# A linear-attention layer with a butterfly FFN: output stores issued behind the spreading of reciprocals instead of ahead of it

## The chip, the cores and the metric

The kernel runs on one core of a Trainium2 chip. The metric is the device time of one execution in microseconds (us). The core has five engines with an instruction queue each: TensorE (PE, matrix products into PSUM), VectorE (DVE), ScalarE (ACT), GpSimd (POOL) and SyncE (SP), which here only issues DMAs. The engines run on their own and wait for each other with semaphores. Each carries out its queue strictly in order, so a wait at its head holds everything behind it.

## What is computed

`x` is 4 x 1024 x 128 in float32. The reference, cut to what matters:

```python
def attn(x):                       # 16 heads of 64
    q, k, v = split(x @ W_qkv)
    q, k = relu(q @ W_f + b_f), relu(k @ W_f + b_f)
    kv = einsum('bhnd,bhne->bhde', k, v)
    out = einsum('bhnd,bhde->bhne', q, kv)
    out = out / (einsum('bhnd,bhd->bhn', q, k.sum(axis=2))[..., None] + 1e-06)
    return out @ W_out + b_out

def ffn(x):                        # 128 -> 512 -> 128
    h = butterfly(x @ W_exp + b_exp, up_weights)
    h = butterfly(gelu(h + up_bias), down_weights)
    return h @ W_con + b_con + down_bias

x = layernorm(x + attn(x))
out = layernorm(x + ffn(x))
```

## The kernel before

The weights are folded at the start (`W_f` into the projections, the butterflies into `wup` and `wdn`, `W_out` into head maps). The tokens are then handled as eight chunks n = 0 to 7 of 512 tokens, two for each batch element. A chunk has eight steps `a`, one for each pair of heads, 64 in all. The order of work is written by hand: a loop over `SLOTS` = 43 slots `s` runs on each engine, tables (`NORM_SLOT`, `ATT_T_SLOT`, `X1T_SLOT`, `Y_SLOT`, ...) say which chunk's piece each engine does in which slot, and the last chunk is finished after the loop in two halves.

What a chunk n goes through, as far as the change touches it:

- PE makes the normaliser `norm(n)`, ACT copies it to `recip`, DVE takes the reciprocal (L1183) and signals `s_r`.
- SP, in `spread(n)`, waits for `s_r`, writes `recip` to DRAM in four DMAs (L438, 8 KB each) and loads it back, broadcast over partitions, with eight DMAs of 256 KB into `recips` (L446). They go in four pairs i = 0 to 3; pair i of a chunk waits until DVE has used the old contents, `s_qn` at least `PAIRS * (n - 1) + RC * (i + 1)`. The last pair so waits for step 8n - 1.
- DVE, in `normalise_q(a)`, multiplies `q` by `recips` into `qn` (L1199) and signals `s_qn`. In the first six chunks `qn` is split in high and low parts (ACT `qn_hi`, DVE `qn_lo`, L1098); PE adds the step to `attn_ps` (L590, and L724 and L718 for the last two chunks).
- PE transposes the attention result (L599), DVE adds `x` (`add_x`, L1226) and takes statistics (L1208, L1212), POOL makes `rstd` (`rstd_of`, L537 and L540), DVE normalises `x1` (L1217).
- POOL, in `with_bias(n)` (slot `X1T_SLOT`), writes `x1` plus the bias into `y[:, n % 2]` (L533) and signals `s_pre`. `y` has two halves only, so from n = 2 on it first waits for `s_out[n % 2]`, the store of chunk n - 2.
- PE makes the up products (L590 into `ring`), ACT the gelu (L1003), PE the down products into `spare_ps` (L765).
- DVE, in `residual(n)` (slot `Y_SLOT`), adds those to `y` (L1237) and takes statistics, POOL makes `rstd`, DVE normalises `y` (L1217) and signals `s_yo`.
- SP, in `store_out(n)`, waits for `s_yo` and writes `y[:, n % 2]` to DRAM (L452, 256 KB), which raises `s_out[n % 2]` when it has landed.

The order of POOL near the end is: `with_bias(3)` in slot 28, `rstd` of y(2) in 30, `with_bias(4)` in 32, `rstd` of y(3) in 34, of x1(5) in 35, `with_bias(5)` in 36, `rstd` of y(4) in 37, of x1(6) in 39, `with_bias(6)` in 40. The order of DVE in slot 35 is: product of step 50, reciprocal of chunk 7, `add_x(5)` with its statistics, product of step 51, normalisation of x1(5). In slot 37 it is: product of step 54, low part of x1T, `residual(4)` with its statistics, product of step 55, normalisation of y(4); in slot 38 the product of step 56 follows. PE's head maps of the last batch element (L698, slot 35) go into the PSUM bank `desk`, which `add_x(5)` frees.

Of the kernel before, what the change touches and what calls it, by code (L numbers as in the profile page):

```python
# [5 lines left out]
def postln_linear_attention_butterfly_ffn_kernel(  # L6
# [183 lines left out]
    with ctx:  # L190
# [193 lines left out]
        def _(sp):  # L384
# [49 lines left out]
            def spread(n):  # L434

                sp.wait_ge(s_r, n + 1)
                for j in range(4):
                    sp.dma_start(recip_rows[n, :, j * QT:(j + 1) * QT], recip[32 * j:32 * j + 2 * PAIRS, :])\  # L438
                        .then_inc(s_rst, 16)
                sp.wait_ge(s_rst, 64 * (n + 1))  # L440
                rows = recip_rows[n, :, :].rearrange("(o p h) t -> h o p t", o=1, h=2)
                for i in range(PAIRS // RC):
                    if n:
                        sp.wait_ge(s_qn, PAIRS * (n - 1) + RC * (i + 1))
                    for h in range(2):
                        sp.dma_start(recips[h * D:(h + 1) * D, i, :, :],  # L446
                                     rows[h, :, i * RC:(i + 1) * RC, :].to_broadcast([D, RC, CH]))\
                            .then_inc(s_rc[i], 16)

            def store_out(n):  # L450
                sp.wait_ge(s_yo, n + 1)
                sp.dma_start(out_view[n, :, :, :], y[:, n % 2, :, :]).then_inc(s_out[n % 2], 16)  # L452
# [17 lines left out]
            spread(0)  # L470
            load_down(8)
            for n in range(1, LAST + 4):
                if n >= 4:

                    store_out(n - 4)
                if n < ALLCH:
                    spread(n)
                if n == 1:
                    sp.wait_ge(s_br, 3 * LOCAL)
                    for dst, src in [(bout_row, b_out), (bdn_row, down_bias), (bcon_row, b_con)]:  # L480
                        sp.dma_start(dst, src.rearrange("(o n) -> o n", o=1).to_broadcast([128, C])).then_inc(s_rows, 16)
            for g in range(2):
                sp.wait_ge(s_yo, LAST + 1 + g)
                sp.dma_start(out_view[LAST, :, 2 * g:2 * g + 2, :], y[:, LAST % 2, 2 * g:2 * g + 2, :])\
                    .then_inc(s_out[LAST % 2], 16)
# [920 lines left out]
```

## Time and profile before

| | before |
|---|---|
| median of three runs | 342.95 us |
| lowest, highest | 342.01, 343.72 us |
| the profiled execution: time | 342.01 us |
| the profiled execution: span | 340.1 us |
| PE busy | 318.9 us, 94% |
| DVE, ACT, POOL busy | 232.5, 159.5, 101.7 us |
| `recips` loads (L446) | 64 of 256 KB |
| stores of `y` (L452) | 7 of 256 KB |

The span is the stretch that the profiler covers. The chain that ended last follows the work back from the last instruction: 67% of it is PE, 15% DVE, 6% DMA, 3% POOL. Its share says on which engines a delay would show in the time. The trace also names for each idle time the event that ended it.

### The profile page before, as it was taken

To read this page: it belongs to the slowest core of one execution; us is meant where nothing else is said; L and a number is where in the kernel's file an instruction comes from. 1 tells how busy PE (TensorE), PEld (TensorE's weight loads), DVE (VectorE), ACT (ScalarE), POOL (GpSimd) and SP (SyncE) were. 2 spreads that over 40 slices of the span, in tenths; PEclk is the share of its full clock that TensorE was granted. 3 is DMA by queue.
4 is the path that set the end of the run, shared out by engine and by line. 5 is a ranking of instruction groups with operands and counts; after the bars stand their busy time and mean duration, and the time that the engine had idled before them with its cause. 6 is when DMAs were issued, how large, how long until landed. Compare 5 with 4: busy or idle time off the path is not lost.

```text
span 340.1 us, 5536 instructions
## 1 busy us (share of the span) xinstructions
PE 318.9 (94%) x2041; PEld 240.2 (71%) x2041; DVE 232.5 (68%) x475; ACT 159.5 (47%) x269; POOL 101.7 (30%) x92
## 2 busy tenths in 40 slices
PE   5999899999979999999999989999999788999993
PEld 5776567767657767677769667777797567668892
DVE  3649999969598587866640885638726865647845
ACT  3633236535457454565662645445555365222340
POOL 4068999970000001401200131011203221342613
PEclk9999999999999999999999999999999999999998
DMA  6993425666604700630073012801090138253012
GB/s 185 234 328 104 147 67 184 153 219 162 155 2 106 170 0 5 175 74 3 4 177 71 1 32 69 184 1 32 8 235 11 33 86 196 65 127 93 0 33 63
DMA packets 25762, 33.95 MB, mean 100 GB/s; under 512 B 3944, under 2 KB 14600, under 8 KB 25736
## 3 DMA queue, kind: packets, MB, share of 16 engines
q1 hardware_dynamic: 25576, 33.57, 38.4%
q8 instruction: 16, 0.26, 0.3%
q14 instruction: 10, 0.08, 0.1%
q10 hardware_dynamic: 160, 0.03, 0.0%
HBM read 31.24 MB, written 2.36 MB: 99 GB/s over the span
## 4 chain that ended last, share of the span: by engine, by line
PE 67%; DVE 15%; DMA 6%; issue 5%; POOL 3%; SPq 2%; ACT 1%; POOLq 0%; DVEq 0%; ACTq 0%
PE ring L590 23%; PE kx_ps L664 11%; PE attn_ps L590 7%; PE spare_ps L765 7%; DMA x<-_L_ffn_down_weights_dram 5%; PE ring L684 3%; PE ring L644 3%; PE desk L599 3%; DVE qn L1199 2%; PE desk L698 2%; PE desk L673 2%; POOL rstd L540 2%; DVE late L1116 2%; DVE stats L1208 2%; SPq L446 1%
## 5 line engine op out<-in xcount | busy, mean ns | idle before, releaser
L947 ACT ACTIVATE q<-ring,bf_col 128x512 f32<-128x512 f32 x64 | 43.8, 688 | 51.9 <-PE ring L590 51.4
L537 POOL TENSOR_TENSOR var_eps<-mean_var,ln_eps 128x4 f32<-128x4 f32 x14 | 7.1, 504 | 192.3 <-DVE mean_var L1212 192.3
L664 PE MATMUL kx_ps<-k,xs 128*128 128x512 f32 x128 | 60.1, 592 | 0.0
L940 ACT ACTIVATE k<-ring 128x512 f32<-128x512 f32 x64 | 38.3, 598 | 28.7 <-PE ring L644 28.6
L1199 DVE TENSOR_TENSOR qn<-q,recips 128x512 f32<-128x512 f32 x64 | 42.3, 698 | 4.2 <-DMA recips<-recip_rows 4.2
L1098 DVE TENSOR_TENSOR qn_l<-qn,qn_h 128x512 fp32r<-128x512 f32 x48 | 32.3, 685 | 15.8 <-ACT qn_h L933 15.4
L520 POOL TENSOR_TENSOR y<-hid,y_up 128x512 f32<-128x512 f32 x18 | 34.8, 1957 | 16.7 <-DMA hid<-in_L_ffn_up_weights_dram 15.7
L933 ACT ACTIVATE qn_h<-qn 128x512 fp32r<-128x512 f32 x48 | 29.6, 627 | 18.1 <-DVE qn L1199 18.1
L1171 DVE TENSOR_TENSOR k_total<-k_total,k 128x1024 f32<-128x1024 f32 x24 | 36.5, 1522 | 0.9 <-ACT k L940 0.7
L590 PE MATMUL ring<-xT_h,wq_h 128*128 128x512 f32 x64 | 35.6, 556 | 1.2 <-ACT hid L1003 1.2
L664 PEld LDWEIGHTS kx_ps<-k,xs 128*128 128x128 f32 x128 | 23.9, 189 | 17.9 <-issue 15.4
L1003 ACT ACTIVATE hid<-ring,bup_col 128x512 f32<-128x512 f32 x28 | 19.2, 687 | 23.4 <-PE ring L590 23.3
L590 PE MATMUL ring<-wk_h,xT_h 128*128 128x512 f32 x64 | 29.2, 456 | 0.2 <-DVE xT_l L1098 0.2
L765 PE MATMUL spare_ps<-wdn,hid 128*128 128x128 f32 x224 | 26.7, 276 | 0.0
L765 PEld LDWEIGHTS spare_ps<-wdn,hid 128*128 128x128 f32 x224 | 25.9, 192 | 1.0 <-issue 0.8
L644 PE MATMUL ring<-bf_rows,ones_r 128*128 128x512 f32 x64 | 25.3, 396 | 0.0
L590 PE MATMUL ring<-xT_h,wq_l 128*128 128x512 f32 x64 | 25.3, 395 | 0.0
L590 PE MATMUL ring<-wk_l,xT_h 128*128 128x512 f32 x64 | 25.2, 395 | 0.0
L590 PE MATMUL ring<-xT_l,wq_h 128*128 128x512 f32 x64 | 25.2, 394 | 0.0
L590 PE MATMUL ring<-wk_h,xT_l 128*128 128x512 f32 x64 | 25.2, 393 | 0.0
L590 PE MATMUL attn_ps<-qn_h,m_h 128*128 128x512 f32 x48 | 19.7, 409 | 1.4 <-DVE qn_l L1098 1.4
L533 POOL TENSOR_TENSOR y<-x,rows 128x512 f32<-128x512 f32 (+1 forms) x9 | 17.5, 1948 | 11.3 <-DVE x L1217 7.4
(157 smaller groups left out, 572.6 us busy)
## 6 DMA issues: line engine op xcount, KB each, us to landing
recips<-recip_rows SPq DMA_DIRECT2D x64, 256.0 KB, 5.3
hid<-in_L_ffn_up_weights_dram SPq DMA_DIRECT2D x9, 512.0 KB, 4.4
x<-_L_ffn_down_weights_dram SPq DMA_DIRECT2D x9, 512.0 KB, 6.1
xs<-in_L_attn_x_dram SPq DMA_DIRECT2D x4, 512.0 KB, 6.8
out_dram<-y SPq DMA_DIRECT2D x7, 256.0 KB, 2.4
q<-in_L_attn_W_qkv_dram SPq DMA_DIRECT2D x2, 512.0 KB, 7.3
q<-in_L_attn_W_qkv_dram SPq DMA_DIRECT2D x2, 256.0 KB, 2.9
q<-in_L_attn_W_out_dram SPq DMA_DIRECT2D x2, 256.0 KB, 9.0
```

The costliest lines, as they stand in the source:

```text
L520: g.tensor_tensor(term_up[f].rearrange("p (hi j lo) -> p hi j lo", j=2, lo=lo), w[:, :, :, :, f], yv[:, :, f:f + 1, :].to_broadcast([128, ...
L590: last = t_.matmul(dst, lhsT, rhs, start=start and n == 0, stop=stop and n == len(pairs) - 1)
L644: t_.matmul(dst, ones_r[:, :], bf_rows[:, :], start=False, stop=True).then_inc(s_made, 1)
L664: t_.matmul(kx_ps[half], xs[b % XBUF][:, t, :], k[kt % KRING][:, half * CH:(half + 1) * CH], start=t == 0, stop=t == TILES - 1).then_inc(s ...
L765: last = t_.matmul(dst, hid[:, j, i * 128:(i + 1) * 128], wdn[:, j, :], start=j == 0, stop=j == HT - 1)
L933: a_.activation(dst, src, ACT.Copy).then_inc(done, 1)
L940: a_.activation(k[kt % KRING][:, half * CH:(half + 1) * CH], bank(("k", kt, half))[:, :], ACT.Relu).then_inc(s_taken, 1)
L947: a_.activation(q[:, i % QRING, :], bank(("q", i))[:, :], ACT.Relu, bias=bf_col[:, :])\
L1003: a_.activation(hid[:, i, :], bank(("up", f))[:, :], ACT.Gelu, bias=bup_col[:, i:i + 1])\
L1098: v.tensor_tensor(dst, src, high.bitcast(fp32), ALU.subtract).then_inc(done, 1)
L1171: v.tensor_tensor(k_total[:, :], k_total[:, :], k[kt % KRING][:, :], ALU.add).then_inc(s_ks, 1)
L1199: v.tensor_tensor(qn[:, a % NRING, :], q[:, a % QRING, :], recips[:, a % PAIRS // RC, a % RC, :], ALU.mult).then_inc(s_qn, 1)
```

## The change

The stores of the loop over n are issued after `spread(n)` and not before it. No instruction is added or taken away.

```diff
             for n in range(1, LAST + 4):
-                if n >= 4:
-
-                    store_out(n - 4)
                 if n < ALLCH:
                     spread(n)
                 if n == 1:
                     sp.wait_ge(s_br, 3 * LOCAL)
                     for dst, src in [(bout_row, b_out), (bdn_row, down_bias), (bcon_row, b_con)]:
                         sp.dma_start(dst, src.rearrange("(o n) -> o n", o=1).to_broadcast([128, C])).then_inc(s_rows, 16)
+                if n >= 4:
+                    store_out(n - 4)
```

SP's queue around the last spread, before: the store of chunk 3 stands in front of `spread(7)`, and the stores of chunks 4 to 6 behind it. In brackets stand the semaphores that an instruction waits for.

```order
L452 DMA out_0_dram<-y 128x4x128 [waits y_normalised]
L438 DMA recip_rows<-recip 16x128 [waits recip_done]
L438 DMA recip_rows<-recip 16x128 x3
L446 DMA recips<-recip_rows 64x2x512 [waits qn_done,recip_stored]
L446 DMA recips<-recip_rows 64x2x512
L446 DMA recips<-recip_rows 64x2x512 [waits qn_done]
L446 DMA recips<-recip_rows 64x2x512
L446 DMA recips<-recip_rows 64x2x512 [waits qn_done]
L446 DMA recips<-recip_rows 64x2x512
L446 DMA recips<-recip_rows 64x2x512 [waits qn_done]
L446 DMA recips<-recip_rows 64x2x512
L452 DMA out_0_dram<-y 128x4x128 [waits y_normalised] x3
```

The end of the same queue in the changed kernel (`out_0_dram` is the output, `y_normalised` the semaphore `s_yo`):

```order
L438 DMA recip_rows<-recip 16x128 x3
L446 DMA recips<-recip_rows 64x2x512 [waits qn_done,recip_stored]
L446 DMA recips<-recip_rows 64x2x512
L446 DMA recips<-recip_rows 64x2x512 [waits qn_done]
L446 DMA recips<-recip_rows 64x2x512
L446 DMA recips<-recip_rows 64x2x512 [waits qn_done]
L446 DMA recips<-recip_rows 64x2x512
L446 DMA recips<-recip_rows 64x2x512 [waits qn_done]
L446 DMA recips<-recip_rows 64x2x512
L452 DMA out_0_dram<-y 128x4x128 [waits y_normalised] x4
```

The store of chunk 3 now stands behind the last pair of `recips` loads, with those of chunks 4 to 6. The stores of chunks 0, 1 and 2 have gone behind `spread(4)`, `spread(5)` and `spread(6)` in the same way.

POOL's queue is the same in both kernels. It waits for the stores here, from `with_bias(4)` to the `rstd` of y(4) (`x1_done` is `s_x1`, `down_bias_row_done` is `s_brow`, `mean_var_0` belongs to x1 and `mean_var_1` to y):

```order
L533 TENSOR_TENSOR y<-x1,rows 128x512 [waits out_0_stored,down_bias_row_done,x1_done]
L537 TENSOR_TENSOR var_eps1<-mean_var1,ln_eps 128x4 [waits mean_var_1_done]
L540 TENSOR_TENSOR rstd1<-var_eps1,minus_half 128x4 [waits var_eps_1_done]
L537 TENSOR_TENSOR var_eps0<-mean_var0,ln_eps 128x4 [waits mean_var_0_done]
L540 TENSOR_TENSOR rstd0<-var_eps0,minus_half 128x4 [waits var_eps_0_done]
L533 TENSOR_TENSOR y<-x1,rows 128x512 [waits out_1_stored,down_bias_row_done,x1_done]
L537 TENSOR_TENSOR var_eps1<-mean_var1,ln_eps 128x4 [waits mean_var_1_done]
L540 TENSOR_TENSOR rstd1<-var_eps1,minus_half 128x4 [waits var_eps_1_done]
```

What moved relative to these rows is only the moment at which `out_0_stored` and `out_1_stored` are raised.

## Rows read from the trace of the kernel before

**Rows 1.** The page: busy us of each engine; one group (busy, mean ns, idle).

```profile
PE 318.9 (94%) x2041; PEld 240.2 (71%) x2041; DVE 232.5 (68%) x475; ACT 159.5 (47%) x269; POOL 101.7 (30%) x92
...
L1171 DVE TENSOR_TENSOR k_total<-k_total,k 128x1024 f32<-128x1024 f32 x24 | 36.5, 1522 | 0.9 <-ACT k L940 0.7
```

**Rows 2.** Timeline of SP: start, length in us, line, what, count.

```profile
244.94 5.13 SPq L446 DMA_DIRECT2D recips<-recip_rows  x8
...
276.24 5.13 SPq L446 DMA_DIRECT2D recips<-recip_rows  x8
286.90 0.40 SPq L452 DMA_DIRECT2D out_dram<-y  x1
291.42 1.70 SPq L438 DMA_DIRECT2D recip_rows<-recip  x4
```

**Rows 3.** Timeline of SP: last pair of spread(7), then store 4.

```profile
304.64 1.22 SPq L446 DMA_DIRECT2D recips<-recip_rows  x2
306.94 0.40 SPq L452 DMA_DIRECT2D out_dram<-y  x1
```

**Rows 4.** Issue to landing, issues at 249.5, 280.8, 304.6 with 305.3, and 306.9.

```profile
recips<-recip_rows SPq DMA_DIRECT2D x1, 256.0 KB, 8.0
...
recips<-recip_rows SPq DMA_DIRECT2D x1, 256.0 KB, 7.2
...
DMA to landing us min/median/max: 3.6/3.8/4.1
...
out_dram<-y SPq DMA_DIRECT2D x1, 256.0 KB, 2.8
```

**Rows 5.** Timeline of POOL, in brackets the idle time before and its releaser.

```profile
141.08 1.30 POOL L533 TENSOR_TENSOR y<-x,rows 128x512 f32<-128x512 f32 x1
...
284.07 0.55 POOL L537 TENSOR_TENSOR var_eps<-mean_var,ln_eps 128x4 f32<-128x4 f32 x1 [10.29 <-DVE mean_var L1212]
...
296.56 2.85 POOL L533 TENSOR_TENSOR y<-x,rows 128x512 f32<-128x512 f32 x1 [1.23 <-DVE x L1217]
304.12 0.56 POOL L537 TENSOR_TENSOR var_eps<-mean_var,ln_eps 128x4 f32<-128x4 f32 x1 [4.70 <-DVE mean_var L1212]
...
319.88 0.20 POOL L537 TENSOR_TENSOR var_eps<-mean_var,ln_eps 128x4 f32<-128x4 f32 x1 [2.79 <-DVE mean_var L1212]
```

**Rows 6.** Timeline of DVE.

```profile
141.14 2.31 DVE L1171 TENSOR_TENSOR k_total<-k_total,k 128x1024 f32<-128x1024 f32 x1
...
258.17 0.69 DVE L1098 TENSOR_TENSOR qn_l<-qn,qn_h 128x512 fp32r<-128x512 f32 x1 [1.12 <-ACT qn_h L933]
...
285.76 1.12 DVE L1217 TENSOR_SCALAR y<-y,mean_var,rstd 128x128 f32<-128x128 f32 x4 [1.19 <-POOL rstd L540]
...
290.44 0.95 DVE L1183 RECIPROCAL recip<-recip 128x128 f32<-128x128 f32 x1 [2.96 <-ACT recip L984]
291.60 0.69 DVE L1226 TENSOR_TENSOR x<-desk,xs 128x512 f32<-128x512 f32 x1 [0.21 <-PE desk L599]
...
296.40 1.89 DVE L1199 TENSOR_TENSOR qn<-q,recips 128x512 f32<-128x512 f32 x3
...
305.80 1.12 DVE L1217 TENSOR_SCALAR y<-y,mean_var,rstd 128x128 f32<-128x128 f32 x4 [1.19 <-POOL rstd L540]
```

**Rows 7.** Timeline of PE where DVE releases it.

```profile
292.35 1.09 PE L698 MATMUL desk<-vo,kx 128*64 128x128 f32 x16
...
307.66 1.13 PE L718 MATMUL attn_ps<-k_total,qn 128*128 128x128 f32 x8 [0.47 <-DVE qn L1199]
```

**Rows 8.** Timeline of PE at start and end; window row (granted clock: before last two).

```profile
3.68 1.94 PE L599 MATMUL ring<-ident,q 128*128 128x128 f32 x8 [3.68 <-DMA q<-in_L_attn_W_qkv_dram]
...
9.22 1.26 PE L599 MATMUL kx_ps<-ident,xs 128*128 128x128 f32 x8
...
332.28 1.95 PE L765 MATMUL attn_ps<-wdn,hid 128*128 128x128 f32 x16
...
337.00:338.00 1.00, 0.00 (x0) 0.00 (x0) 0.60 (x2) 0.00 (x0) 0.10 (x1) 0.67 0.43 131
```

## The prediction

> **What bounds the kernel now.** I read the page first: TensorE is busy for 94% of the span and the other engines for much less [rows 1], so a stall of another engine costs something only where TensorE runs out of work behind it. Next I read the queue that the change rearranges, the SyncE (SP) timeline [rows 2, 3]: when each spread and each store is issued. Then when those DMAs land [rows 4], and then, in order of dependence, the three engines that stand behind a landed store: POOL, which adds the bias into `y` [rows 5], VectorE (DVE), which waits for POOL's `rstd` [rows 6], and TensorE, which waits for DVE [rows 7]. I count chunks as n = 0 to 7. `spread(n)` is four small writes and then eight 256 KB loads of `recips`; the last pair is held by `s_qn` until all eight steps of chunk n-1 are normalised. `store_out(m)` writes chunk m out of `y[:, m % 2]`. `with_bias(m + 2)` on POOL overwrites that half, so it waits for the store to land, and every later POOL instruction stands behind it in order.
>
> **What moves.** Nothing is added or removed. Four stores (m = 0 to 3) go from in front of `spread(m + 4)` to behind it; those of m = 4 to 6 have no spread in their turn.
>
> **What it gives: nothing.** A spread could start earlier only if SP sat at the store's wait while `s_r` was already there. DVE produces both signals in program order, first the end of `y`, then the reciprocal. The closest case is m = 3: the store is issued at 286.90 and takes 0.40, the first write of spread(7) follows at 291.42 [rows 2]. SP has waited over 4 us between them, so the gain is 0.
>
> **What it costs, when a store lands.** In the only place where a store now follows a `recips` pair closely, the pair's loads are issued at 304.64 and 305.25 and land 3.6 and 4.1 later, at 308.24 and 309.35; the store issued at 306.94 lands 2.8 later, at 309.74 [rows 3, 4], which is 0.4 after the pair. So I let a moved store land 0.4 after the last load of its spread; the other end is a whole further load, 1.1, the distance of the pair's two landings.
> Store 1 goes behind spread(5): its last load is issued at 249.45 (250.07 less one issue of 0.61) and lands 8.0 later, at 257.45; the store at 257.85. Store 2 behind spread(6): 280.76 + 7.2 = 287.96; the store at 288.35 [rows 2, 4]. For store 0, behind spread(4) at an earlier place, I take the same latency and no cost: there as at store 1, the next `rstd` that POOL owes is far off, and that is an estimate from store 1.
>
> **What with_bias then takes.** Its rows show 1.30 and 2.85 [rows 5]. The 2.85, at 296.56, began beside three products of `q` and `recips` on DVE, which have both inputs in SBUF and last until 298.3; the 1.30, at 141.08, began first, and DVE's sum of `k_total` beside it took 2.31, where the mean of such a sum is 1.52 [rows 1, 5, 6]. So one waits for the other, and 1.30 is POOL's own time. The small `var_eps` is likewise 0.56 or 0.20, and from its end to DVE's start, over `rstd`, are 305.80 - 304.12 - 0.56 = 1.12 [rows 5, 6]. In the two stalls below DVE stands still, so I take 1.30 + 0.20 + 1.12 and 0.1 of handovers, 2.7 from landing to DVE; the other end is 2.85 and 0.56, 4.6 in all.
>
> The Trainium skill (SBUF — State Buffer, "Who interferes with whom") says the same of the mechanism: a VectorE instruction with two SBUF inputs and a GpSimd instruction that reads SBUF share a read interface, and the one that comes second is blocked until the first ends. By that rule alone each stall has the short price; by the row of 2.85 each would be 1.55 us dearer.
>
> **Stores 0 and 1.** After with_bias(3) POOL owes the `rstd` of y(2), which needs statistics that DVE takes only after its residual and so after 258.8; the addition is done at 257.9 + 1.3 = 259.2. So no `rstd` is late. But at 258.17 DVE makes a `qn_l` of 0.69 with two SBUF inputs [rows 6], on the chain that ends last there. POOL would have begun 0.3 earlier, so DVE loses 257.9 + 1.3 - 258.17 = **1.0**. If the store lands after 258.2, it is 0; I keep 0 and 1.1 as ends.
>
> **Store 2.** POOL stands at with_bias(4) until 288.35. Behind it is the `rstd` of y(3), which ran at 284.07 and released DVE at 285.76 [rows 5, 6]. Now DVE gets it at 288.4 + 2.7 = 291.1, 5.3 late. Behind DVE stand its normalisation (1.03), one product (0.64), the reciprocal of chunk 7, then add_x. The reciprocal had 2.96 of idle time before it and started at 290.44; it now starts at 292.75. `add_x(5)` follows 0.87 later, at 293.6 instead of 291.60 [rows 6]. TensorE's head maps started at 292.35, right when add_x was finished [rows 7]: from there everything is **2.0** late (4.6 at the dear end, 2.6 more).
>
> **Store 3, the large one.** The last pair of spread(7) waits for the product of step 55, which DVE makes in slot 37 after the residual of y(4). DVE then waits for the `rstd` of y(4), behind which all further products stand. POOL reaches this `rstd` only through with_bias(5), which ran at 296.56 before and now waits for store 3, queued behind that very pair. In the times of before: landing 309.74 as above (the pair and a store fill the engines until about 309.2 in either case), DVE goes on at 309.74 + 2.7 = 312.4; it went on at 305.80 [rows 5, 6]. That is **6.6** late, 9.2 at the dear end. Nothing covers it: TensorE had already been idle for 0.47 at 307.66 waiting for DVE's next product [rows 7], and its own up products are used up. What is late next is all of the last chunk, as a whole.
>
> **TensorE's clock.** An idle time of 0.5 + 6.6 = 7.1 us is long. At the end of the trace TensorE is idle from 334.2, and in the stretch 337 to 338 the granted clock averages 0.67, falling from 2.4 to 1.2 GHz [rows 8]. What running at the low level costs is seen at the start: the 24 matmuls of 128x128 between 3.68 and 9.22 take 5.54 us, against 24 x 1.95 / 16 = 2.9 for the same kind at the end [rows 8]; the clock column shows no drop there, the rows do. Loss **2.6**. After the stall TensorE sets the pace again, so I take 2.6, with 0 as the other end. In the stall of 2.0 I expect no drop.
> The Trainium skill (TensorE: Matmul & The Clock Gate, "Part 1: The HAM clock gate") has the engine fall back to its lower level once it has been idle, and run at it first when work returns. Without that the sum below would be 9.6 instead of 12.2.
>
> **Sum.** 1.0 + 2.0 + 6.6 + 2.6 = 12.2. The span of 340.1 becomes 352.3 and the profiled execution's 342.01 becomes 354.2; that execution was the lowest of three, and on their median of 342.95 it is **355.2**, which I give.
>
> **Rivals.**
> A: the stalls come, the clock doesn't fall (or TensorE's slow part is hidden). For it: the clock column is coarse at the start. Against: 7 us is longer than the idle time at the end. 342.95 + 9.6 = 352.6.
> B: the stalls are at their dear ends, since stores land a whole load later and POOL's addition takes 2.85: 1.0 + 4.6 + 9.2 + 2.6 = 17.4, 360.3; half of that excess gives 357.8. For it: the last such addition is 2.85 [rows 5]. Against: DVE is idle in the stalls.
> C: the last stall alone, as the earlier ones fade in slack: 6.6 + 2.6, 352.2.
> D, the other side: the store still lands in time, and a spread rid of the store ahead of it brings `recips` sooner; gain up to the store's issue of 0.40, 342.5. It decides only if store 3 lands before about 301 (304.12 less 2.85), which needs its place in the queue to be passed well before step 55; or if `s_r` is ready while SP sits at a store. The rows have 4 us on the wrong side.
> E: POOL is late but DVE's wait isn't on the path, no change, 343. Against: TensorE was waiting for exactly this product.
>
> **How the numbers follow.** Forecast 0.55, A 0.14, B 0.16, C 0.10, D 0.02, E 0.03. The range runs from A at the lowest run (342.01 + 2.0 + 6.6 = 350.6) to near B, 359. A measurement of this kernel tells about 0.5% from no change; slower by more than that 0.95, within 0.03, faster 0.02.
>
> **What would show it.** In the changed trace: on SP the last pair of loads and store 3 right behind it; an idle time of POOL before with_bias(5) of some 14 us ended by the store's DMA; DVE's normalisation of y(4) about 7 us after its statistics; a hole of 7 us in TensorE right after, and matmuls of twice the length behind it; a smaller hole of 2 us some 15 us earlier. It would be wrong if POOL's waits end on the DVE as before, or if store 3 lands before the product of step 55.

## The result, and the profile after

| | before | changed |
|---|---|---|
| median | 342.48 us (4 runs, 341.92 to 343.72) | 355.14 us (4 runs, 354.68 to 356.60) |
| ratio, with its 95% interval | | 1.037 (1.033 to 1.042) |
| profiled execution: time, span | 342.01, 340.1 us | 354.17, 352.3 us |
| PE busy | 318.9 us, 94% | 321.5 us, 91% |
| mean granted clock of TensorE | 0.996 | 0.981 |

The change makes the kernel 12.7 us slower by the medians. The forecast was 355.2 in a range of 350.6 to 359. The sum came out better than its terms did, and the sections below take it apart. Line numbers of the changed kernel are one lower than before from L473 on, where the diff takes three lines out and puts two back below, so DVE's L1217 is now L1216.

The page of the changed kernel, busy times and the chain that ended last (compare [rows 1]):

```profile
PE 321.5 (91%) x2041; PEld 242.2 (69%) x2041; DVE 232.1 (66%) x475; ACT 159.4 (45%) x269; POOL 95.4 (27%) x92
...
PE 63%; DVE 13%; DMA 8%; issue 5%; SPq 5%; POOL 4%; ACT 1%; POOLq 0%; DVEq 0%; ACTq 0%
```

The work of the engines is the same; the chain has lost a share of PE and gained SP's queue and DMA. The waits of the changed kernel say who pays (engine, line, waited for, us in total, times, longest):

```profile
POOL y L532 <- DMA out_dram<-y: 78.8, 5, 20.7
...
DVE y L1216 <- POOL rstd L539: 19.8, 6, 8.0
...
PE attn_ps L717 <- DVE qn L1198: 7.3, 1, 7.3
```

The first line is the largest and the least important: POOL waited 3.8 us for a store before and now 78.8, most of it time in which nobody wanted POOL. The second and third lines are where the wait is passed on to an engine that is wanted.

SP's timeline in the changed kernel (start, length, line, what, count; compare [rows 2, 3]):

```profile
248.93 0.59 SPq L452 DMA_DIRECT2D out_dram<-y  x1
...
276.19 5.13 SPq L446 DMA_DIRECT2D recips<-recip_rows  x8
281.36 0.60 SPq L452 DMA_DIRECT2D out_dram<-y  x1
...
296.53 12.93 SPq L446 DMA_DIRECT2D recips<-recip_rows  x8
309.50 36.78 SPq L452 DMA_DIRECT2D out_dram<-y  x4
```

Each store leaves SP right behind the last load of its spread. The store of chunk 3 leaves at 309.50, in the kernel before at 286.90. The chain that ended last, in order of time, shows how it gets from there to TensorE:

```profile
308.24 0.57 SPq L446
...
308.85 0.61 SPq L446
...
309.50 3.97 DMA out_dram<-y
...
313.63 1.26 POOL y L532
...
315.13 1.03 POOL rstd L539
...
316.19 0.04 DVE y L1216
```

The store lands at 309.50 + 3.97 = 313.5. Its pair of loads landed 3.6 and 4.0 after their issues, the second at 308.85 + 4.0 = 312.9, so the store is 0.6 us behind it. POOL, DVE and TensorE in the changed kernel, first POOL's timeline (compare [rows 5]):

```profile
256.95 1.30 POOL L532 TENSOR_TENSOR y<-x,rows 128x512 f32<-128x512 f32 x1 [20.75 <-DMA out_dram<-y]
...
288.62 1.27 POOL L532 TENSOR_TENSOR y<-x,rows 128x512 f32<-128x512 f32 x1 [18.42 <-DMA out_dram<-y]
289.85 0.20 POOL L536 TENSOR_TENSOR var_eps<-mean_var,ln_eps 128x4 f32<-128x4 f32 x1
290.13 1.02 POOL L539 TENSOR_TENSOR rstd<-var_eps,minus_half 128x4 f32<-128x4 f32 x1
...
313.63 1.26 POOL L532 TENSOR_TENSOR y<-x,rows 128x512 f32<-128x512 f32 x1 [16.28 <-DMA out_dram<-y]
```

DVE's timeline (compare [rows 6]):

```profile
256.98 1.82 DVE L1097 TENSOR_TENSOR qn_l<-qn,qn_h 128x512 fp32r<-128x512 f32 x1 [1.12 <-ACT qn_h L932]
...
291.19 1.11 DVE L1216 TENSOR_SCALAR y<-y,mean_var,rstd 128x128 f32<-128x128 f32 x4 [6.85 <-POOL rstd L539]
...
292.82 0.94 DVE L1182 RECIPROCAL recip<-recip 128x128 f32<-128x128 f32 x1
293.68 0.62 DVE L1225 TENSOR_TENSOR x<-desk,xs 128x512 f32<-128x512 f32 x1
...
316.19 1.11 DVE L1216 TENSOR_SCALAR y<-y,mean_var,rstd 128x128 f32<-128x128 f32 x4 [7.98 <-POOL rstd L539]
```

And TensorE's (compare [rows 7]):

```profile
294.36 1.91 PE L697 MATMUL desk<-vo,kx 128*64 128x128 f32 x16 [2.32 <-DVE x L1225]
...
318.05 2.05 PE L717 MATMUL attn_ps<-k_total,qn 128*128 128x128 f32 x8 [7.25 <-DVE qn L1198]
319.88 1.06 PE L598 MATMUL desk<-ident,late 128*128 128x128 f32 x4
```

There are three places. At 257 POOL's addition and DVE's `qn_l` start 0.03 apart and DVE's takes 1.82 instead of 0.69. At 291 DVE gets the `rstd` of y(3) late, and TensorE has a hole of 2.32 before the head maps. At 316 DVE gets the `rstd` of y(4) late, and TensorE has a hole of 7.25. Behind both holes the matmuls are long: the head maps take 1.91 instead of 1.09, the first step 2.05 instead of 1.13. The granted clock around the holes, in stretches of 1 us (columns: us, PE, PEld, DVE, ACT, POOL busy, clock, DMA share, GB/s; compare [rows 8]):

```profile
293.00:294.00 1.00, 0.00 (x0) 0.00 (x0) 1.00 (x2) 0.00 (x0) 0.00 (x0) 1.00 0.00 0
294.00:295.00 1.00, 0.64 (x8) 0.64 (x10) 0.96 (x5) 0.00 (x0) 0.00 (x0) 0.74 0.04 8
295.00:296.00 1.00, 1.00 (x12) 0.86 (x9) 0.96 (x8) 0.00 (x0) 0.29 (x1) 0.50 0.09 18
...
298.00:299.00 1.00, 1.00 (x5) 0.67 (x4) 1.00 (x3) 0.91 (x2) 0.00 (x0) 1.00 0.91 283
...
314.00:315.00 1.00, 0.00 (x0) 0.00 (x0) 0.00 (x0) 0.00 (x0) 1.00 (x2) 0.98 0.00 0
315.00:316.00 1.00, 0.00 (x0) 0.00 (x0) 0.00 (x0) 0.00 (x0) 0.92 (x2) 0.50 0.00 0
...
321.00:322.00 1.00, 1.00 (x7) 1.00 (x7) 0.97 (x3) 0.00 (x0) 0.00 (x0) 0.61 0.00 0
322.00:323.00 1.00, 1.00 (x11) 1.00 (x10) 0.96 (x10) 0.00 (x0) 0.00 (x0) 1.00 0.00 0
```

The clock goes to its low level, 1.2 GHz (0.50 in this column), around both holes, around that of 2.3 us too.

To read the sizes, I take the same instructions in both traces and see how late they are. The first is the normaliser matmuls of chunk 4 at 202.62 before and 201.42 after, ahead of everything that the change touches. So the changed kernel was 1.2 us ahead there. Nearly all of this lead arises near 95 us, where DVE waits for a load of the down weights from DRAM, 3.61 us in the one trace and 2.52 in the other: TensorE's matmuls are 0.09 us ahead just before it and 1.22 just behind it (96.57 and 95.35). The change doesn't touch that load. The next normaliser, of chunk 5, is still 1.20 ahead (238.90 and 237.70), so store 0 cost nothing. Against that point, the delay is:

| instruction (start before) | us late | step |
|---|---|---|
| residual of y(2), 258.78 | 1.14 | store 1, beside `qn_l` |
| normaliser of chunk 7, 288.12 | 0.81 | 0.3 comes back |
| head maps, 292.35 | 3.21 | store 2, the wait: 2.4 |
| down products of chunk 4, 296.59 | 4.79 | the clock: 1.6 |
| normalisation of y(4), 305.80 | 11.59 | store 3, the wait: 6.8 |
| down products of chunk 5, 309.96 | 13.37 | the clock: 1.8 |
| last down products, 332.28 | 13.37 | nothing more |

13.37 less the lead of 1.20 is the 12.2 by which the two spans differ. This lead varies from run to run (the normaliser of chunk 4 began anywhere between 201.2 and 204.4 in the traces below), so differences under about 1 us are read against this point of each trace, and the medians are given beside them. Each time below is held against the kernel before as it was measured along with it, which is why that figure differs from one experiment to the next.

### The profile page after: what moved, and what is told of

Same layout as the page of the kernel before. It is cut to its first block, busy times and chain, and to the rows that moved or that the text cites. A ratio compares the mean times of both kernels' runs of the same rounds, so it can differ in the third digit from the quotient of the medians.

```text
span 352.3 us, 5536 instructions
## 1 busy us (share of the span) xinstructions
PE 321.5 (91%) x2041; PEld 242.2 (69%) x2041; DVE 232.1 (66%) x475; ACT 159.4 (45%) x269; POOL 95.4 (27%) x92
## 4 chain that ended last, share of the span: by engine, by line
PE 63%; DVE 13%; DMA 8%; issue 5%; SPq 5%; POOL 4%; ACT 1%; POOLq 0%; DVEq 0%; ACTq 0%
PE ring L589 22%; PE kx_ps L663 12%; PE attn_ps L589 7%; PE spare_ps L764 6%; PE ring L643 3%; PE ring L683 3%; DMA out_dram<-y 3%; SPq L446 3%; PE desk L598 3%; DMA x<-_L_ffn_down_weights_dram 2%; DVE qn L1198 2%; POOL rstd L539 2%; PE desk L697 2%; PE desk L672 2%; DMA bf_col<-in_L_attn_b_f_dram 2%
## 5 line engine op out<-in xcount | busy, mean ns | idle before, releaser
L1097 DVE TENSOR_TENSOR qn_l<-qn,qn_h 128x512 fp32r<-128x512 f32 x48 | 33.2, 703 | 16.6 <-ACT qn_h L932 16.2
L1170 DVE TENSOR_TENSOR k_total<-k_total,k 128x1024 f32<-128x1024 f32 x24 | 35.7, 1486 | 0.7 <-ACT k L939 0.5
L532 POOL TENSOR_TENSOR y<-x,rows 128x512 f32<-128x512 f32 (+1 forms) x9 | 12.9, 1443 | 81.4 <-DMA out_dram<-y 78.8
L1216 DVE TENSOR_SCALAR y<-y,mean_var,rstd 128x128 f32<-128x128 f32 x28 | 8.8, 375 | 19.8 <-POOL rstd L539 19.8
```

Source lines behind the costliest of these rows:

```text
L1097: v.tensor_tensor(dst, src, high.bitcast(fp32), ALU.subtract).then_inc(done, 1)
L1170: v.tensor_tensor(k_total[:, :], k_total[:, :], k[kt % KRING][:, :], ALU.add).then_inc(s_ks, 1)
```

## The experiments

The theory: a store that is queued behind a spread's last pair of loads lands late; POOL's addition into `y` waits for it; what stands behind the addition in POOL's order, the `rstd`, reaches DVE late; DVE's next work reaches TensorE late; and after its idle time TensorE runs at the low clock for some us. The rivals: the prices of the stores don't add, as later slack takes some; the late stores or the fuller queue cost by themselves; the matmuls at the low clock only use up slack.

**One store at a time.** The edit, for m = 3, 2 and 1:

```diff
             for n in range(1, LAST + 4):
-                if n >= 4:
-
+                if n >= 4 and n != m + 4:
                     store_out(n - 4)
                 if n < ALLCH:
                     spread(n)
+                if n == m + 4:
+                    store_out(n - 4)
```

Store 3 alone:

> Only the store of chunk 3 goes behind its spread, spread(7); the other stores stay ahead. Theory (POOL in order behind a store that is queued behind the last pair of loads; each such store has a price of its own): in the changed kernel DVE's normalisation of y(4) came 6.8 us later than the stretch before it had, and the products after TensorE's idle time lost 1.8 us at the low clock, so about +8.6 us on the kernel before, near 351.1, with one hole of 7 us in TensorE and no hole at the head maps. Rival (the stall at chunk 3 is partly inherited from the earlier stores, so the prices do not add): clearly less than 8, or all of the 12.6.

Measured: 351.22 us against 341.58, ratio 1.029 (1.025 to 1.033). In its trace the normalisation of y(4) is 6.8 us late and the last down products 9.5. So the wait has the size that it has in the changed kernel, without any earlier delay, but the low clock costs 2.6 instead of 1.8. TensorE's timeline in this kernel:

```profile
314.68 2.05 PE L719 MATMUL attn_ps<-k_total,qn 128*128 128x128 f32 x8 [7.32 <-DVE qn L1200]
316.52 1.06 PE L600 MATMUL desk<-ident,late 128*128 128x128 f32 x4
317.37 1.92 PE L719 MATMUL attn_ps<-k_total,qn 128*128 128x128 f32 x8
```

The granted clock in stretches of the same kernel (columns as above; the first row is inside the hole, the other two behind it):

```profile
309.00:311.00 2.00, 0.00 (x0) 0.00 (x0) 0.00 (x0) 0.00 (x0) 0.73 (x1) 0.74 0.13 36
...
319.00:320.00 1.00, 1.00 (x7) 1.00 (x6) 0.96 (x8) 0.00 (x0) 0.29 (x1) 0.50 0.00 0
320.00:321.00 1.00, 1.00 (x10) 1.00 (x10) 0.21 (x1) 0.00 (x0) 0.92 (x2) 0.91 0.00 0
```

Store 2 alone:

> Only the store of chunk 2 goes behind spread(6). Theory: DVE waits for the rstd of y(3) some 7 us, add_x(5) is 2.3 us late, TensorE idles about 2.3 us before its head maps and then runs some 3 us at the low clock, which costs another 1.6: about +3.9 us, near 346.4. As the prediction had it (no drop of the clock in so short a hole): +2.0 to +2.4, near 344.7. Rival (a delay there fades in the slack of the later slots): within 1 us of the kernel before.

Measured: 346.30 against 341.58, ratio 1.014 (1.010 to 1.018), which is 4.7 us by the medians. By the trace the head maps are 2.2 us late, the down products behind them 3.8, and it stays at 3.8 to the end. Nothing fades. TensorE's timeline in this kernel:

```profile
295.45 1.09 PE L699 MATMUL desk<-vo,kx 128*64 128x128 f32 x16 [2.42 <-DVE x L1227]
```

Here the head maps still run at the full rate, and the clock falls behind them: it averages 0.77 in the stretch 296 to 297, and 0.50 in the two after it. The price is the same 1.6 us. The first of these stretches:

```profile
296.00:297.00 1.00, 1.00 (x12) 0.78 (x8) 0.96 (x8) 0.41 (x1) 0.20 (x1) 0.77 0.08 17
```

Store 1 alone:

> Only the store of chunk 1 goes behind spread(5). Theory (POOL's addition and DVE's qn_l share a read path; POOL's addition starts just ahead of qn_l): the qn_l near 257 to 258 us takes 1.8 instead of 0.7 us and the kernel is about 1.1 us slower, near 343.6. Rival (the lengthened qn_l is hidden by slack in TensorE's work further on): no change within 0.4 us although the qn_l is long.

Measured: 342.18 (10 runs) against 341.58, ratio 1.0007 (0.998 to 1.003). By the trace `qn_l` takes 1.68, the residual behind it is 1.0 us late, and so are the head maps and the last down products. So slack doesn't take it in the trace; in the time, 0.6 us by the medians, it can't be told from no change. DVE's row in this kernel:

```profile
256.73 1.68 DVE L1099 TENSOR_TENSOR qn_l<-qn,qn_h 128x512 fp32r<-128x512 f32 x1 [1.12 <-ACT qn_h L934]
```

The three prices by the traces, 1.0 + 3.8 + 9.5 = 14.3, against the changed kernel's 13.4: they add, but for the size of the clock's share (2.6 here, 1.8 there).

**The clock apart from the waits.** The changed kernel, with matmuls in TensorE's holes that compute nothing that is wanted:

```diff
+            def fill(f, count):
+                take_ring(("up", f))
+                for _ in range(count):
+                    t_.matmul(bank(("up", f))[:, :], wup_h[:, 0:128], x1T_h[:, :], start=True, stop=True)
...
+                if s == 39:
+                    fill(24, 29)
                 for a in adds(s)[:1]:
                     add_attn(a)
...
+                if s == 35:
+                    fill(18, 9)
                 if s in MAPS_SLOT:
                     head_maps(*MAPS_SLOT[s])
```

> The changed kernel with extra matmuls on TensorE that compute nothing wanted, in its two holes: 9 before the head maps of slot 35 and 29 before the step of slot 39, each 128x512 and some 0.23 us, into a ring bank that is free there; so 2.1 and 6.8 us of the holes of 2.3 and 7.3 us are filled. Theory (1.6 and 1.8 us of the loss are the low clock after the holes): the granted clock stays at 1.00 and the time falls by 3.4 us from the changed kernel's 355.1, to near 351.8. Rival (the matmuls at the low clock are hidden, as the stretch is set by DVE and ACT): the clock stays up and the time stays near 355.

Measured: 351.40 against 341.58, ratio 1.030 (1.023 to 1.036), so 9.8 us above the kernel before, where the changed kernel stood 12.7 above its own (1.033 to 1.042). The two intervals overlap, so the times alone don't settle it; the trace does. In it the last down products are 9.4 us late instead of 13.4. Of these 4.0 us, 3.4 are the clock's: nothing is lost behind either hole here. The rest lies ahead of the holes: `qn_l` took 1.39 instead of 1.82, and the first wait was 0.3 shorter. The second wait is the same. DVE waits for POOL about as long as in the changed kernel, by its timeline in this kernel:

```profile
291.27 1.11 DVE L1225 TENSOR_SCALAR y<-y,mean_var,rstd 128x128 f32<-128x128 f32 x4 [6.75 <-POOL rstd L539]
...
314.78 1.11 DVE L1225 TENSOR_SCALAR y<-y,mean_var,rstd 128x128 f32<-128x128 f32 x4 [8.08 <-POOL rstd L539]
```

And TensorE's timeline of the same kernel, where the matmuls behind the holes are short again:

```profile
294.45 1.09 PE L697 MATMUL desk<-vo,kx 128*64 128x128 f32 x16
...
316.65 1.13 PE L717 MATMUL attn_ps<-k_total,qn 128*128 128x128 f32 x8 [0.60 <-DVE qn L1207]
```

The granted clock is 1.00 in every stretch of 1 us from 290 to 325. The same for store 3 alone (the edit of that kernel, with the filling of slot 39 only):

> The kernel with only the store of chunk 3 moved, with 29 extra matmuls of 128x512 on TensorE in its hole before the step of slot 39. The hole stays 7 us long and is filled up to some 0.5 us. Theory: what is left is POOL's wait alone, 6.9 us above the kernel before, since the low clock behind the hole cost 2.6 us in that kernel's trace; near 349. Rival (the matmuls at the low clock only used slack): as without the filling, 9.5 us above.

Measured: 348.91 against 342.07, ratio 1.018 (1.013 to 1.023); 6.8 by the medians and 6.7 by the trace, which shows the last down products as late as the normalisation of y(4), 6.7 and 6.6. With store 3 alone and nothing filled it was 1.029 (1.025 to 1.033), so here the intervals are apart. The step behind the hole is short again:

```profile
316.10 1.13 PE L719 MATMUL attn_ps<-k_total,qn 128*128 128x128 f32 x8 [0.40 <-DVE qn L1207]
```

The low clock's share is 2.7 to 2.8, the wait's 6.7 to 6.8. So the work at the low clock is on the path that sets the end, in both kernels.

**The place of the store.** In the middle of the spread, ahead of the pair that waits for the step before:

```diff
                 for i in range(PAIRS // RC):
+                    if n >= 4 and i == 3:
+                        store_out(n - 4)
                     if n:
                         sp.wait_ge(s_qn, PAIRS * (n - 1) + RC * (i + 1))
...
-                if n >= 4:
+                if n >= ALLCH:
                     store_out(n - 4)
```

> The stores of chunks 0 to 3 go into the middle of their spread: behind its third pair of loads and ahead of the last pair, which is the one that waits for the step before. Theory (what costs is the place behind the last pair): store 3 is issued near 298 and lands near 303.5, POOL is done with its addition by 304.8 and the rstd of y(4) is 0.3 to 0.7 us late; store 2 lands two loads earlier, near 286, so the reciprocal of chunk 7 is late by 0.1 only; with 0 to 1 us for store 1, the kernel stands 0.4 to 1.7 us above the kernel before, near 343. TensorE has no hole above 1.5 us at these places and the clock stays up. Rival (any place behind the spread's first loads costs much the same, as the queue is full): above 349.

Measured: 343.42 (10 runs) against 342.16, ratio 1.004 (1.001 to 1.007). POOL's timeline in this kernel, ahead of the `rstd` of y(4):

```profile
303.63 1.27 POOL L534 TENSOR_TENSOR y<-x,rows 128x512 f32<-128x512 f32 x1 [9.24 <-DMA out_dram<-y]
304.85 0.20 POOL L538 TENSOR_TENSOR var_eps<-mean_var,ln_eps 128x4 f32<-128x4 f32 x1
```

And DVE's timeline of the same kernel:

```profile
306.18 1.11 DVE L1218 TENSOR_SCALAR y<-y,mean_var,rstd 128x128 f32<-128x128 f32 x4 [2.51 <-POOL rstd L541]
```

DVE waits 2.51 instead of 1.19, so this one store still costs 1.3 us at its place and 1.1 over the trace; I had given it 0.3 to 0.7. The store is issued at 298.03 and POOL starts at 303.63, 5.6 us later, as six loads are ahead of it. The 12.7 us have become 1.3. Almost all of the loss is the place behind the pair that is held by `s_qn`. That the rest is the queue of loads ahead of the store is read from these rows; no run tests it apart.

**POOL's order.** The changed kernel, with POOL's additions for chunks 4 and 5 behind the `rstd` of y(3) and y(4):

```diff
-                if s in X1T_SLOT:
+                if s in X1T_SLOT and X1T_SLOT[s] not in (4, 5):
                     with_bias(X1T_SLOT[s], slice(0, QUADS), X1T_SLOT[s] + 1)
+                if s in (34, 37):
+                    n = 4 if s == 34 else 5
+                    with_bias(n, slice(0, QUADS), n + 1)
```

> The changed kernel, with POOL's additions for chunks 4 and 5 moved behind the rstd of y(3) and of y(4) in POOL's queue; the stores stay behind their spreads and land as late as in the changed kernel. Theory (the loss is POOL's order: the rstd stands behind an addition that waits for a store): both holes vanish, the clock stays up, and 0 to 1.1 us of store 1 is left; near 342.5, if the moved additions cost DVE no more than 1 us. Rival (late stores or the fuller DMA queue cost time by themselves): above 346.

Measured: 342.64 (10 runs) against 342.16, ratio 1.002 (0.9995 to 1.005). The store of chunk 3 is still issued behind the last pair, at 306.62, and POOL's addition still waits for it; the timeline in this kernel shows that the `rstd` is done before:

```profile
305.46 1.01 POOL L539 TENSOR_TENSOR rstd<-var_eps,minus_half 128x4 f32<-128x4 f32 x1
310.90 1.27 POOL L532 TENSOR_TENSOR y<-x,rows 128x512 f32<-128x512 f32 x1 [4.43 <-DMA out_dram<-y]
```

So late stores cost next to nothing by themselves: the last down products are 0.7 us late in the trace, which is store 1's 1.0 less the 0.3 that comes back. What the same order costs in the kernel before:

> The kernel before with POOL's order of the run above: the additions for chunks 4 and 5 behind the rstd of y(3) and of y(4), the stores where they were. It tells what that order costs by itself. The addition for chunk 5 then starts when DVE normalises y(4) and makes the product of step 56, both on the chain; if POOL's addition gets in first, DVE loses up to 1.3 us. Theory: 0 to 1.3 us slower than before, and the kernel with late stores and this order stands above it by no more than the 1.1 us of store 1. Rival (late stores cost by themselves): the two differ by more than 3 us.

Measured: 343.14 (10 runs) against 342.16, ratio 1.001 (0.999 to 1.004), 0.6 us late by the trace. DVE's normalisation of y(4) meets POOL's addition:

```profile
304.61 2.08 DVE L1220 TENSOR_SCALAR y<-y,mean_var,rstd 128x128 f32<-128x128 f32 x4 [1.18 <-POOL rstd L540]
```

The four instructions take 2.08 us here and 1.12 in the kernel before. The same happens at y(3), where the trace shows no delay from it. With the late store they don't meet, since POOL's addition comes 5.5 us later. The two kernels are equal within their intervals.

**A version that might beat both.** In the kernel before, the same meeting costs DVE 1.0 us at the normalisation of y(2), where POOL adds the bias to the last chunk of `x` from 262.49 on. DVE's row in the kernel before:

```profile
262.55 2.08 DVE L1217 TENSOR_SCALAR y<-y,mean_var,rstd 128x128 f32<-128x128 f32 x4 [1.19 <-POOL rstd L540]
```

The kernel before with this addition one slot earlier:

```diff
-                if s == NO_KEYS + 2:
+                if s == NO_KEYS + 1:
```

> The kernel before, with POOL's addition of the bias to the last chunk of x one slot earlier (slot 29 instead of 30), where DVE is idle. In the kernel before it starts at 262.49, beside DVE's first normalisation of y(2), which takes 1.3 instead of 0.34 us, on the chain that ends last. Theory (the shared read path costs DVE one addition there and TensorE feels it): 1.0 us faster than the kernel before. Rival (slack behind it hides this): no change within 0.4 us, with the normalisation short.

> The same kernel as the run with POOL's addition to the last chunk of x in slot 29, measured again, since its ratio of 0.998 had an interval of 0.9945 to 1.0009. Theory: its trace has the normalisation of y(2) at 1.12 us for four instructions instead of 2.08 and stays 1.0 us ahead of the kernel before from there on, so 0.3% faster. Rival (slack takes it): ratio of 1.000, with an interval that leaves out 0.997.

Measured: ratio 0.998 (0.9945 to 1.001) first, 340.75 against 342.16, and 0.9996 (0.997 to 1.0025) again, 342.03 against 342.07. DVE's row in the second:

```profile
262.61 1.12 DVE L1217 TENSOR_SCALAR y<-y,mean_var,rstd 128x128 f32<-128x128 f32 x4 [1.19 <-POOL rstd L540]
```

In both traces the normalisation has lost its 1.0 us (2.08 before, 1.12 now), and the last down products come 1.0 earlier. The times don't settle it: both intervals hold 1.000 and 0.997, as a 1 us effect stands against a start that varies by more. The forecast of 1.0 us is borne out by the traces alone: that this kernel is faster isn't shown by the times, and the second interval allows it to be up to 0.25% slower.

## Why the prediction was right or wrong, point by point

- *What it gives: nothing.* Right in its result: SP waits for `s_r` in the changed kernel too, and its spread(7) starts as soon as DVE's reciprocal is done (292.82 + 0.94 = 293.76). The margin of 4 us that the prediction read in the kernel before is smaller there, 1.5 us, as the reciprocal now follows the normalisation of y(3), which is done at 292.30, with only one product between. But 0.3 us come back elsewhere, which I had not looked for. Before, the addition for chunk 4 ran at 271.5 to 273.8 beside DVE's work; the two `qn_l` at 273.40 took 1.54 there and take 1.22 in the changed kernel.
- *When a store lands.* 0.4 after the last load was the estimate; it was 0.6 for store 3 (313.5 against 312.9). Store 2 landed at 281.36 + 7.10 = 288.46, against 280.71 + 7.3 = 288.0 for its last load, so 0.4 to 0.5. The dear end of a whole load was not met.
- *What with_bias then takes.* 1.27 and 1.26, `var_eps` 0.20, `rstd` 1.02: the short prices, in both stalls. 2.7 us from landing to DVE: 313.48 to 316.19 is 2.7.
- *Stores 0 and 1.* 1.0 forecast, 1.1 in the trace of the changed kernel and 1.0 with store 1 alone. Store 0 cost nothing, as forecast. POOL won the race for first place by 0.03 us (256.95 and 256.98), where I had 0.3. The price hangs on this lead: in the four kernels with this store late, POOL is ahead by 0.03, 0.13, 0.17 and 0.46 us, and `qn_l` takes 1.82, 1.71, 1.68 and 1.39.
- *Store 2.* The wait: 2.0 forecast, 2.4 in the changed kernel and 2.2 alone. *In the stall of 2.0 I expect no drop*: this step failed, and the prediction gave no row for it. The clock fell and cost 1.6 us; the run with store 2 alone shows it, and so does the one with the holes filled, where the matmuls are short again.
- *Store 3.* The wait: 6.6 forecast, 6.8 measured, and 6.8 with store 3 alone.
- *TensorE's clock.* Behind the large hole 2.6 forecast, 1.8 in the changed kernel, 2.6 with store 3 alone (by the filled run 2.7 to 2.8). The mechanism is shown by the filled runs. The prediction took it from a single stretch of low clock at the kernel's start, and behind a hole it is not one size: the two traces have a hole of the same 7.3 us, and the clock is low from the resumed work at 318.05 to about 321.8 in one, and from 314.68 to about 320.2 in the other. It had fallen at about 315 in the first and about 310 in the second. What sets these moments is not shown.
- *The sum.* 12.2 forecast, 13.4 from the normaliser of chunk 4 on in the changed kernel. The terms that were missed are 1.6 for the clock behind the first hole, 0.1 and 0.4 and 0.2 for the waits, less 0.8 for the clock behind the second and less 0.3 that came back. The profiled span shows 12.2, as this execution was already 1.2 us ahead before the change acts, and so the agreement of the spans to 0.1 us is luck; 12.7 by the medians is the figure to hold against 12.2. That it is so close is in part luck too, as the missed 1.6 behind the first hole is offset by the 0.8 and 0.3.
- *Rivals.* A (no loss at the clock) is excluded by the filled runs, B by POOL's rows of 1.26 and 1.27. C (the earlier stalls fade) is excluded by the kernel with store 2 alone. D and E, no loss at all, are excluded by the 12.7 us.

The Trainium skill (SBUF — State Buffer, "Who interferes with whom") had the shared read interface as the mechanism for 1.30 against 2.85, and the rows agree: 1.26 and 1.27 where DVE stood still, 1.82 for a `qn_l` of 0.69 where DVE came second. It also names `tensor_scalar` among the VectorE operations that may take both ports, and the normalisations of 2.08 and 1.12 us agree with that.

## What to carry to other kernels

A DMA whose landing frees a buffer should not stand behind DMAs that wait for a consumer: what it costs is read from who waits for the buffer and, above all, from what stands behind that waiter in its own order. If the DMA's place can't be helped, move the waiting instruction behind the ones that others need; here this took back 12 of the 12.7 us without touching the DMA queue. When TensorE gets a hole, price the work behind it as well as the hole: here that added 1.6 us behind the one and 1.8 to 2.8 us behind the other.

## What the runs showed that I had not expected

- The granted clock went to 1.2 GHz around a hole of 2.3 us, and in the kernel with store 2 alone it did so only when work had resumed (head maps at the full rate from 295.45, clock at 0.77 in 296 to 297).
- The low clock behind a hole of 7.3 us cost 1.8 us in one kernel and 2.6 in another with the same instructions behind it.
- A POOL addition of 1.3 us beside a DVE normalisation (`tensor_scalar`, one tensor in SBUF) costs DVE 1.0 us (2.08 instead of 1.12), nearly as much as beside a `tensor_tensor` with two (1.82 instead of 0.69).
